# Perceiver stack on eight cores: the first cross-attention fetches its value weights before the pair loop and its output weights late, and GpSimd's context pieces wait for the clips

## The chip, the cores and the metric

The kernel runs on all 8 cores of one Trainium2 chip, one batch entry on each core, with no exchange between cores. A core has TensorE (PE, matrix products; PEld is its weight load), VectorE (DVE), ScalarE (ACT), GpSimd (POOL) and SyncE (SP), which here only issues DMAs. The metric is the device time of the slowest core in microseconds. Cores 0 to 3 are one die, cores 4 to 7 the other.

## The reference, cut to what matters

Six blocks with residual sums follow one another; the change lies in the first. Per core `latents` is 64x256 and `context` 1024x256, with 16 heads of 64.

```python
lat = layer_norm(latents, ln_lat_g, ln_lat_b)
ctx = layer_norm(context, ln_ctx_g, ln_ctx_b)
q = (lat @ Wq).reshape(b, n, HEADS, DHEAD).transpose(0, 2, 1, 3)
kv = ctx @ Wkv
k, v = jnp.split(kv, 2, axis=-1)
...
k = apply_rope(k, cos[None, None], sin[None, None])
attn = jnp.einsum('bhnd,bhsd->bhns', q, k) * scale
attn = jnp.clip(attn, -11.0, 11.0)
attn = jax.nn.softmax(attn, axis=-1)
out = jnp.einsum('bhns,bhsd->bhnd', attn, v)
out = out.transpose(0, 2, 1, 3).reshape(b, n, INNER)
return out @ Wo + bo
...
x = x + _L0_xattn_ref(_layernorm(x, axis=-1), ctx_1024, ...)
x = x + _L0_attn_ref(...)      # then the first FFN, a second
x = x + _L0_ffn_ref(...)       # cross-attention over the same context
x = x + _L1_xattn_ref(ctx_1024, _layernorm(x, axis=-1), ...)
```

## The kernel before, in words

Each engine has one program, written out by hand and run in order; semaphores tie the engines together. Nothing is planned at run time: the order in the source is the order on the engine.

**The first cross-attention** (`cross0_*`) starts with the context rows: two DMAs bring them into `raw`, VectorE normalises them, TensorE transposes them and they are split into a high and a low part (`ctxT_hi`, `ctxT_lo`), since a product is made of three matmuls (lines 74, 75 and 76). Then comes a loop over 8 pairs of heads, numbered 0 to 7. For a pair, TensorE makes the keys (12 matmuls of 128x512 into `psA`, or `psF` and `psC` for pairs 1 and 3). VectorE multiplies the keys with the sines (`ks`) and the cosines (`kc`), lines 467 and 469. The half of the rotation that needs other partitions is done by DMA: SyncE issues four copies of 128 KB from `ks` to `kr` (line 362, here "the swap"). VectorE then adds `kr` to `kc` (line 475, "the addition"), TensorE makes the scores (line 107), VectorE clips them (line 480), ScalarE takes the exponential and its high part `ph` (lines 251, 258), VectorE takes the low part `pl` (line 264, "the rest"), and TensorE sums the context rows with these weights (24 matmuls of 128x258, "the sums"). The value projection of a pair (line 311) comes two or three pairs later, since the value weights are applied after the sums. In a turn j of the loop VectorE runs: clip j, addition j+1, the two multiplications of pair j+3, rest j. TensorE runs: scores j, keys j+3, turn and values of an earlier pair, sums j-1. The keys of pair j+3 wait for the multiplications of pair j+2 from pair 5 on.

**SyncE's queue.** All transfers are issued by SyncE in the order of its program. `Stream` holds one list of 1 MB weights with their slots; each call of `k.stream.load(sp)` issues the next one. Before, the list begins `wk0, wq0, wv0, wo0, wk1, a0_qk, a0_vc, f0_w1, f0_w2`. `wk0` and `wq0` are issued at the start, and one further weight behind each swap from pair 1 on. Of these, `wv0` (slot c) is first needed by the value projection in turn 3, `wk1` (slot e) by ScalarE in turn 4 (line 709), `wo0` (slot d) at the very end of the stage (line 92), and `a0_qk` and `a0_vc` (slots f and g) by the self-attention behind it.

**GpSimd** builds the low parts of the key weights (line 378) and of the context rows (line 394, eight pieces). Behind them it applies the second cross-attention's gain and shift to the rows in `raw`, eight pieces u of a product and a sum (`ctx1_gained_pool`, lines 742 and 744), which only the end of the stage reads: TensorE turns them from turn 5 on. These pieces wait for `ctx_rows`, which is loaded behind the swap of pair 1, and for the last of the eight low parts.

The stage ends with the output projection and its residual sum (`fold_vector`, line 212, "the fold").

Of the kernel before, what the change touches and what calls it, by code (L numbers as in the profile page):

```python
# [344 lines left out]
def cross0_sync(sp, k):  # L345
    c, i = k.c0, k.i
    sp.dma_start(k.x[:, :], i.x).then_inc(k.x_loaded, 16)
    sp.dma_start(k.rows0[:, :, :], i.rows0).then_inc(k.rows0_loaded, 16)
    for part in range(2):
        tiles = slice(part * KT // 2, (part + 1) * KT // 2)  # L350
        sp.dma_start(k.raw[:, tiles, :], i.ctx.rearrange("(p k) d -> p k d", k=KT)[:, tiles, :]).then_inc(c.loaded[part], 16)
    sp.dma_start(k.tables[:, :], i.tables).then_inc(k.tables_loaded, 16)
    k.stream.load(sp)
    sp.dma_start(c.cos, i.cos).then_inc(c.angles_loaded, 16)
    sp.dma_start(c.sin, i.sin).then_inc(c.angles_loaded, 16)
    k.stream.load(sp)

    for j in range(PAIRS):
        sp.wait_ge(c.sined, j + 1)
        for quad in range(4):  # L360
            to, of = 32 * quad, 32 * (quad ^ 1)
            sp.dma_start(c.kr[j % 2][to:to + 32, :], c.ks[j % 2][of:of + 32, :]).then_inc(c.swapped[j % 2], 16)
        if j == 1:
            sp.dma_start(k.ctx_rows[:, :, :], i.ctx_rows).then_inc(k.ctx_rows_loaded[0], 16)
            sp.dma_start(k.mask8[:, :], i.mask).then_inc(k.mask_loaded[0], 16)
        if j >= 1:
            k.stream.load(sp)

    sp.wait_ge(c.scored, PAIRS)
    sp.dma_start(k.scales[:, :, :], i.f0_scales).then_inc(k.scales_loaded[0], 16)  # L370
    sp.dma_start(k.rows1[:, :, :], i.rows1).then_inc(k.rows1_loaded[0], 16)
    k.stream.load(sp, len(k.stream.order))
# [364 lines left out]
def ctx1_gained_pool(pool, k):  # L737
    c = k.p1
    pool.wait_ge(*k.ctx_rows_loaded)
    pool.wait_ge(k.c0.rows_lo, KT)  # L740
    for u in range(KT):
        pool.tensor_tensor(k.raw[:, u, :], k.raw[:, u, :], k.ctx_rows[:, 0, :], ALU.mult).then_inc(c.multiplied, 1)
        pool.wait_ge(c.multiplied, u + 1)
        pool.tensor_tensor(k.raw[:, u, :], k.raw[:, u, :], k.ctx_rows[:, 1, :], ALU.add).then_inc(c.shifted, 1)
# [843 lines left out]
def allocate(nc, sc, i):  # L1588
    sb, ps, sem, sems = sc.sb, sc.ps, sc.sem, sc.sems
    k = Names(nc=nc, i=i)  # L1590
# [31 lines left out]
              for n, u in enumerate("hl"))  # L1622
# [11 lines left out]
    c = k.c0 = Names(wkh=wkh, wkl=wkl, cos=ws[:, 0:S], sin=ws[:, S:2 * S], pr=turned[:, S:].rearrange("p (t q) -> p t q", t=KT),  # L1634
                     w=weighing(KT, 0), fold=folding(1), **sems(
        "c0", "angles_loaded var_ready std_ready normed wk_hi wk_lo turned gained turned_lo rows_hi rows_lo keys signed sined multiplied "
        "roped scored clipped"))
# [43 lines left out]
    c = k.c1 = Names(w=weighing(K9, PAIRS), n=norm_tensors(sc, "o1_norm", norms, 5, 0), **sems(  # L1681
        "c1", "latents_hi latents_lo latents_made latents_copied latents_turned latents_keyed scored masked topped topT peaked spread shifted done "
        "lifted"))
# [38 lines left out]
    for region, of, count in (("turned", turned_region, 3), ("weights", weights_region, 2), ("probs", probs_region, 3),  # L1722
# [6 lines left out]
    h = lambda layer, g, part: (f"f0_h{layer + 1}{2 * g + part}", i.f0_h[layer, g, part])  # L1729
    e1 = lambda j: (f"e1_{j}", i.e1[j])  # L1730
    k.stream = Stream(sc, slots, [
        ("wk0", i.wk0, "a", None), ("wq0", i.wq0, "b", None), ("wv0", i.wv0, "c", None), ("wo0", i.wo0, "d", None),
        ("wk1", i.wk1, "e", None), ("a0_qk", i.a0_qk, "f", None), ("a0_vc", i.a0_vc, "g", None),
        ("f0_w1", i.f0_w1, "a", (k.c0.wk_lo, 4)), ("f0_w2", i.f0_w2, "b", (k.q0.projected, 1)),
        (*h(0, 0, 0), "probs_h0", read0), (*h(0, 0, 1), "probs_h1", read0), (*h(0, 1, 0), "rows_h0", read0),
        (*h(0, 1, 1), "rows_h1", read0), (*h(1, 0, 0), "c", (k.c0.w.valued, PAIRS)), (*h(1, 0, 1), "d", (k.c0.fold.done, 1)),
# [149 lines left out]
```

## Time and profile before

| | us |
|---|---|
| median of 3 runs | 295.61 |
| lowest and highest | 294.01 and 296.01 |
| the profiled execution's own time | 296.31 |
| its span, slowest core (core 4) | 294.5 |
| spans of the eight cores | 290.5 to 294.5 |

The profile shows core 4 unless a row's group says otherwise. The span runs from the first to the last instruction of a core; the execution's own time is 1.8 us longer. PE is busy 88% of the span, DVE 58%, ACT 41% and POOL 20%, but these are averages over six stages. Times in rows count from the core's own span start.

### The profile page before, as it was taken

How to read it: one execution, taken by the hardware profiler on the slowest of the kernel's cores; microseconds unless marked ns; L12 is line 12 of the kernel's file. 1: busy time of each engine (PE TensorE's matmuls, PEld its weight loads, DVE VectorE, ACT ScalarE, POOL GpSimd, SP SyncE). 2: the span in 40 equal slices, each digit the busy share in tenths (PEclk: the TensorE clock that was granted, in tenths of full speed). 3: DMA queues.
4: the chain of work that ended last, by engine and by line, in shares of the span. 5: the costliest groups of instructions: out<-in, count | busy, mean ns of one | idle time of the engine just before them, and what ended most of it. 6: DMA issues, size and time to landing. Idle time of an engine off the chain costs nothing.

```text
span 294.5 us, 5594 instructions; the slowest of 8 cores (290.5 to 294.5 us)
## 1 busy us (share of the span) xinstructions
PE 260.5 (88%) x2292; PEld 207.2 (70%) x2292; DVE 169.8 (58%) x348; ACT 121.6 (41%) x206; POOL 58.7 (20%) x55
## 2 busy tenths in 40 slices
PE   7689895999899999897989897798987898998994
PEld 7676684899898746664657587697977776775551
DVE  2797879877743248643125388897864053466332
ACT  2183430446787538452313207244546322071210
POOL 0005999103242200000250000333330020000000
PEclk9999998989999999999999999999999999999999
DMA  6953999999723996034229600099970199100000
GB/s 90 355 179 71 164 254 232 238 228 235 195 82 109 280 295 282 1 142 179 108 105 282 284 2 0 2 287 329 320 280 0 47 292 354 61 2 0 2 0 9
DMA packets 8937, 46.94 MB, mean 159 GB/s; under 512 B 1488, under 2 KB 1744, under 8 KB 5840
## 3 DMA queue, kind: packets, MB, share of 16 engines
q1 hardware_dynamic: 8912, 46.59, 53.5%
q8 instruction: 18, 0.29, 0.4%
q14 instruction: 7, 0.06, 0.1%
HBM read 42.32 MB, written 0.07 MB: 144 GB/s over the span
## 4 chain that ended last, share of the span: by engine, by line
PE 63%; DVE 21%; issue 5%; DMA 5%; ACT 3%; SPq 1%; DVEq 0%; ACTq 0%
PE psA L1053 5%; DMA workspace<-workspace 3%; PE psE L1540 3%; PE psE L83 3%; PE psA L74 3%; PE psF L74 3%; PE psF L76 3%; PE psF L75 3%; DMA raw<-in_ctx 2%; PE psF L114 2%; PE psE L92 2%; DVE workspace L1152 2%; DVE workspace L1126 2%; PE psA L75 2%; PE psA L76 2%
## 5 line engine op out<-in xcount | busy, mean ns | idle before, releaser
L264 POOL TENSOR_TENSOR pl<-workspace,ph 128x1152 fp32r<-128x1152 f32 x5 | 13.3, 2667 | 51.0 <-ACT ph L258 51.0
L74 PE MATMUL psE<-ctx_hi,ph 128*128 128x258 f32 x68 | 20.1, 296 | 2.8 <-DVE pl L264 2.8
L74 PE MATMUL psF<-ctx_hi,ph 128*128 128x258 f32 x68 | 20.2, 296 | 0.0
L75 PE MATMUL psE<-ctx_lo,ph 128*128 128x258 f32 x68 | 19.3, 284 | 0.0
L76 PE MATMUL psE<-ctx_hi,pl 128*128 128x258 f32 x68 | 19.3, 284 | 0.0
L75 PE MATMUL psF<-ctx_lo,ph 128*128 128x258 f32 x68 | 19.2, 283 | 0.0
L76 PE MATMUL psF<-ctx_hi,pl 128*128 128x258 f32 x68 | 19.2, 282 | 0.0
L74 PEld LDWEIGHTS psE<-ctx_hi,ph 128*128 128x128 f32 x68 | 13.0, 191 | 3.6 <-DVE pl L264 3.2
L114 PEld LDWEIGHTS psA<-ident 128*128 128x128 f32 x118 | 13.7, 192 | 1.6 <-issue 1.5
L114 PE MATMUL psA<-ident 128*128 128x128 f32 x118 | 14.8, 279 | 0.0
L251 ACT ACTIVATE turned<-turned 128x1024 f32<-128x1024 f32 x8 | 8.5, 1059 | 14.2 <-DVE turned L480 14.2
L114 PE MATMUL psE<-ident 128*128 128x128 f32 x80 | 12.4, 328 | 1.5 <-POOL ident L386 1.5
L469 DVE TENSOR_TENSOR workspace<-psA,workspace 128x1024 f32<-128x1024 f32 x10 | 11.8, 1218 | 2.9 <-PE psA L76 2.9
L1152 DVE TENSOR_REDUCE workspace<-workspace 128x128 f32<-128x1152 f32 x6 | 13.2, 2209 | 0.1
L264 DVE TENSOR_TENSOR pl<-turned,ph 128x1024 fp32r<-128x1024 f32 x8 | 10.9, 1361 | 4.0 <-ACT ph L258 4.0
L114 PEld LDWEIGHTS psE<-ident 128*128 128x128 f32 x80 | 12.1, 242 | 1.5 <-POOL ident L386 1.5
L75 PEld LDWEIGHTS psE<-ctx_lo,ph 128*128 128x128 f32 x68 | 13.1, 192 | 0.0
L76 PEld LDWEIGHTS psE<-ctx_hi,pl 128*128 128x128 f32 x68 | 13.0, 192 | 0.0
L75 PEld LDWEIGHTS psF<-ctx_lo,ph 128*128 128x128 f32 x68 | 12.9, 190 | 0.0
L74 PEld LDWEIGHTS psF<-ctx_hi,ph 128*128 128x128 f32 x68 | 12.9, 190 | 0.0
L76 PEld LDWEIGHTS psF<-ctx_hi,pl 128*128 128x128 f32 x68 | 12.9, 189 | 0.0
L480 DVE TENSOR_SCALAR turned<-psB 128x1024 f32<-128x1024 f32 x8 | 9.8, 1224 | 4.4 <-PE psB L107 4.3
(440 smaller groups left out, 662.8 us busy)
## 6 DMA issues: line engine op xcount, KB each, us to landing
workspace<-workspace SPq DMA_DIRECT2D x32, 128.0 KB, 7.0
turned_e<-in_e SPq DMA_DIRECT2D x3, 768.0 KB, 9.6
probs_e<-in_e SPq DMA_DIRECT2D x3, 768.0 KB, 8.2
rows_e<-in_e SPq DMA_DIRECT2D x3, 768.0 KB, 12.8
slot_b<-in_f_w SPq DMA_DIRECT2D x2, 1024.0 KB, 9.3
probs_h<-in_f_h SPq DMA_DIRECT2D x2, 1024.0 KB, 8.5
rows_h<-in_f_h SPq DMA_DIRECT2D x2, 1024.0 KB, 14.5
weights_e<-in_e SPq DMA_DIRECT2D x2, 768.0 KB, 13.3
```

The source lines that it names most:

```text
L74: pe.matmul(out, lh, rh, start=start, stop=False)
L75: pe.matmul(out, lh, rl, start=False, stop=False)
L76: return pe.matmul(out, ll, rh, start=False, stop=stop)
L83: last = pe.matmul(to[N * h:N * h + N, 0:width], xT[:, k, :], w[:, k, h * width:(h + 1) * width], start=(k == 0), stop=(k == KD - 1))
L114: pe.matmul(bank[:, 0:P], k.ident[:, :], k.ident[:, :], start=True, stop=True)
L251: a.activation(pr, pr, ACT.Exp).then_inc(w.exped, 1)
L264: engine.tensor_tensor(w.pl[e % 2][:, 0:w.tiles, :], pr, w.ph[e % 2][:, 0:w.tiles, :].bitcast(F32), ALU.subtract).then_inc(w.rested, 1)
L469: last = v.tensor_tensor(to, k.psA[:, :], by, ALU.mult)
L480: v.tensor_scalar(c.pr.rearrange("p t (h n) -> p h t n", h=2), k.psB[:, :].rearrange("p (h t n) -> p h t n", h=2, t=KT), CLIP, -CLIP, ALU. ...
L1053: last = pe.matmul(t.sums[g][N * h:N * h + N, :], t.hT[layer % 2][:, slice_, :], w[:, s, h * F0_GROUP:(h + 1) * F0_GROUP], start=(slice_ = ...
L1152: v.tensor_reduce(c.top[:, cols], c.pr[j % 2][:, :, cols].rearrange("p k q -> p q k"), AX.X, ALU.max).then_inc(c.topped, 1)
L1540: last = pe.matmul(k.psE[N * h:N * h + N, 0:D], t.hT[j % RING][:, N * h:N * h + N], w[:, h, :], start=(j == 0), stop=(j == COUPLES - 1))
```

## The change

The stream's list takes `wo0` out of its place behind `wv0` and puts it behind `a0_vc`. SyncE issues `wv0` together with `wq0`, ahead of the loop, and the loop issues one weight behind each swap from pair 2 on instead of from pair 1 on: `wk1`, `a0_qk`, `a0_vc`, `wo0`, `f0_w1`, `f0_w2` behind the swaps of pairs 2 to 7. GpSimd's piece u of the second context's gain and shift waits for clip number 2 + u // 2, counted from 1: pieces 0 and 1 for the clip of pair 1, pieces 2 and 3 for that of pair 2, pieces 4 and 5 for pair 3, pieces 6 and 7 for pair 4. No instruction is added to an engine apart from these waits, and none is removed.

```diff
@@ cross0_sync
     sp.dma_start(c.sin, i.sin).then_inc(c.angles_loaded, 16)
-    k.stream.load(sp)
+    k.stream.load(sp, 2)
 
     for j in range(PAIRS):
@@
-        if j >= 1:
+        if j >= 2:
             k.stream.load(sp)
@@ ctx1_gained_pool
     for u in range(KT):
+        pool.wait_ge(k.c0.clipped, 2 + u // 2)
         pool.tensor_tensor(k.raw[:, u, :], k.raw[:, u, :], k.ctx_rows[:, 0, :], ALU.mult).then_inc(c.multiplied, 1)
         pool.wait_ge(c.multiplied, u + 1)
@@ allocate
-        ("wk0", i.wk0, "a", None), ("wq0", i.wq0, "b", None), ("wv0", i.wv0, "c", None), ("wo0", i.wo0, "d", None),
-        ("wk1", i.wk1, "e", None), ("a0_qk", i.a0_qk, "f", None), ("a0_vc", i.a0_vc, "g", None),
+        ("wk0", i.wk0, "a", None), ("wq0", i.wq0, "b", None), ("wv0", i.wv0, "c", None),
+        ("wk1", i.wk1, "e", None), ("a0_qk", i.a0_qk, "f", None), ("a0_vc", i.a0_vc, "g", None), ("wo0", i.wo0, "d", None),
```

SyncE's queue from the query weights to the swap of pair 2, as a piece of the difference. `workspace<-workspace` is a swap (x4) or two of them (x8), and `slot_c` holds the value weights.

```order
 L138 DMA slot_b<-in_wq 128x2048
+L138 DMA slot_c<-in_wv 128x2048
 L362 DMA workspace<-workspace 32x1024 x8
 L364 DMA ctx_rows<-in_ctx_rows 128x512
 L365 DMA mask<-in_mask 128x8
-L138 DMA slot_c<-in_wv 128x2048
-L362 DMA workspace<-workspace 32x1024 x4
-L138 DMA slot_d<-in_wo 128x2048
 L362 DMA workspace<-workspace 32x1024 x4
 L138 DMA slot_e<-in_wk 128x2048
```

The value weights left the place between `ctx_rows` and the swap of pair 2, and the output weights the place between the swaps of pairs 2 and 3.

SyncE's queue from the swap of pair 4 to the first FFN weight behind that of pair 6, again as a piece of the difference.

```order
 L362 DMA workspace<-workspace 32x1024 x4
 L138 DMA slot_g<-in_a_vc 128x2048
+L362 DMA workspace<-workspace 32x1024 x4
+L138 DMA slot_d<-in_wo 128x2048
 L362 DMA workspace<-workspace 32x1024 x4
 L138 DMA slot_a<-in_f_w 128x2048
```

`a0_vc` moved from behind the swap of pair 5 to behind that of pair 4, and the output weights came in behind that of pair 5; from the swap of pair 6 on the queue is as before.

GpSimd's low parts of the rows and the first pieces of the gain and shift, before, with the semaphores each row waits for:

```order
L394 TENSOR_TENSOR ctx_lo_50<-raw,ctx_hi_49 128x256 [waits c0_rows_hi] x8
L742 TENSOR_TENSOR raw<-raw,ctx_rows 128x256 [waits c0_rows_lo,c0_loaded0]
L744 TENSOR_TENSOR raw<-raw,ctx_rows 128x256 [waits p1_multiplied]
L742 TENSOR_TENSOR raw<-raw,ctx_rows 128x256
L744 TENSOR_TENSOR raw<-raw,ctx_rows 128x256 [waits p1_multiplied]
```

The same rows in the changed kernel, where the lines are numbered one higher:

```order
L394 TENSOR_TENSOR ctx_lo_50<-raw,ctx_hi_49 128x256 [waits c0_rows_hi] x8
L743 TENSOR_TENSOR raw<-raw,ctx_rows 128x256 [waits c0_clipped,c0_rows_lo,c0_loaded0]
L745 TENSOR_TENSOR raw<-raw,ctx_rows 128x256 [waits p1_multiplied]
L743 TENSOR_TENSOR raw<-raw,ctx_rows 128x256 [waits c0_clipped]
L745 TENSOR_TENSOR raw<-raw,ctx_rows 128x256 [waits p1_multiplied]
```

No row moved; each product has a wait on VectorE's clip in front of it. What is queued behind these pieces on GpSimd are two casts for the self-attention's masks and the low parts of the second cross-attention's keys.

## Rows read from the trace of the kernel before

**Rows 1.** Spans and mean granted TensorE clock, four of eight cores.

```profile
core 0: 290.5 us, clock 0.977
core 1: 292.5 us, clock 0.967
...
core 4: 294.5 us, clock 0.990
...
core 7: 292.0 us, clock 0.994
```

**Rows 2.** VectorE, core 4, in time: start, duration, line, tile.

```profile
30.12 1.23 DVE L475 TENSOR_TENSOR workspace<-workspace 128x1024 f32<-128x1024 f32 x1 [0.16 <-DMA workspace<-workspace]
...
39.21 1.67 DVE L264 TENSOR_TENSOR pl<-turned,ph 128x1024 fp32r<-128x1024 f32 x1
40.98 1.23 DVE L480 TENSOR_SCALAR turned<-psB 128x1024 f32<-128x1024 f32 x1
44.78 1.59 DVE L475 TENSOR_TENSOR slot_h<-slot_h,workspace 128x1024 f32<-128x1024 f32 x1 [2.58 <-DMA workspace<-workspace]
46.30 2.34 DVE L469 TENSOR_TENSOR workspace<-psA,workspace 128x1024 f32<-128x1024 f32 x2
...
99.39 0.41 DVE L212 TENSOR_TENSOR x<-x,psE 64x256 f32<-64x256 f32 x1 [4.44 <-PE psE L92]
```

**Rows 3.** TensorE, core 4: scores of pair 2, first matmul of keys 5.

```profile
46.43 1.16 PE L107 MATMUL psB<-qd,slot_h 64*64 64x64 f32 x64 [2.31 <-DVE slot_h L475]
48.70 0.80 PE L74 MATMUL psA<-ctxT_hi,wk_hi 128*128 128x512 f32 x1 [1.10 <-DVE workspace L469]
```

**Rows 4.** Core 4 by stretch: busy us by engine, clock, DMA share, GB/s.

```profile
20.00:22.00 2.00, 2.00 (x10) 1.62 (x10) 1.93 (x6) 1.97 (x3) 0.00 (x0) 1.00 0.03 8
48.00:50.00 2.00, 1.30 (x3) 1.11 (x4) 2.00 (x2) 0.00 (x0) 1.92 (x3) 0.66 1.03 227
50.00:52.00 2.00, 2.00 (x6) 1.52 (x6) 1.65 (x4) 0.78 (x2) 1.92 (x4) 0.50 1.05 289
```

**Rows 5.** SyncE, core 4: the queue around the swap of pair 2.

```profile
32.04 0.43 SPq L138 DMA_DIRECT2D slot_c<-in_wv  x1
33.18 3.36 SPq L362 DMA_DIRECT2D workspace<-workspace  x4
```

**Rows 6.** DMA issues, core 4: size and us from issue to landing.

```profile
slot_b<-in_wq SPq DMA_DIRECT2D x1, 1024.0 KB, 13.4
slot_c<-in_wv SPq DMA_DIRECT2D x1, 1024.0 KB, 9.8
slot_d<-in_wo SPq DMA_DIRECT2D x1, 1024.0 KB, 12.8
```

**Rows 7.** GpSimd, core 4: first product and sum of the gained rows.

```profile
35.96 1.53 POOL L742 TENSOR_TENSOR raw<-raw,ctx_rows 128x256 f32<-128x256 f32 x1
37.56 0.72 POOL L744 TENSOR_TENSOR raw<-raw,ctx_rows 128x256 f32<-128x256 f32 x1
```

**Rows 8.** VectorE, core 1: additions of pairs 0 and 2.

```profile
30.98 1.22 DVE L475 TENSOR_TENSOR workspace<-workspace 128x1024 f32<-128x1024 f32 x1 [0.16 <-DMA workspace<-workspace]
...
43.61 1.34 DVE L475 TENSOR_TENSOR slot_h<-slot_h,workspace 128x1024 f32<-128x1024 f32 x1 [0.52 <-DMA workspace<-workspace]
```

**Rows 9.** Core 1, a stretch of the loop: columns as in rows 4.

```profile
60.00:70.00 10.00, 10.00 (x118) 9.07 (x116) 7.24 (x8) 4.78 (x8) 1.29 (x1) 0.81 0.87 239
```

**Rows 10.** VectorE, core 7: addition 0, addition 2, clips 3 and 5, fold.

```profile
30.75 1.23 DVE L475 TENSOR_TENSOR workspace<-workspace 128x1024 f32<-128x1024 f32 x1 [0.16 <-DMA workspace<-workspace]
...
44.66 1.56 DVE L475 TENSOR_TENSOR slot_h<-slot_h,workspace 128x1024 f32<-128x1024 f32 x1 [1.80 <-DMA workspace<-workspace]
...
56.04 1.22 DVE L480 TENSOR_SCALAR turned<-psB 128x1024 f32<-128x1024 f32 x1
...
71.01 1.22 DVE L480 TENSOR_SCALAR turned<-psB 128x1024 f32<-128x1024 f32 x1 [0.95 <-PE psB L107]
...
96.88 0.41 DVE L212 TENSOR_TENSOR x<-x,psE 64x256 f32<-64x256 f32 x1 [4.43 <-PE psE L92]
```

## The prediction

> **What bounds the kernel now.** I read the spans of all cores first, since the metric is the slowest of eight, then VectorE in order of time through the first stage, and then the other engines at the places where VectorE waits. The spans lie between 290.5 and 294.5 us [rows 1]. The fold that closes the first stage starts at 99.39 on core 4 and at 96.88 on core 7; to the ends of their spans it is 195.1 us on both (294.5 - 99.39 and 292.0 - 96.88) [rows 1, 2, 10]. What comes behind the first stage costs the same everywhere, so the cores differ only by what happens ahead of the fold, and what the change takes off there comes off the total.
>
> Ahead of the fold there are two terms. The first is the start: the addition of pair 0 starts at 30.12 on core 4, 30.98 on core 1 and 30.75 on core 7 [rows 2, 8, 10]. The second is the loop. On core 4, VectorE ends the clip of pair 1 at 42.2 (40.98 and 1.23), and the addition of pair 2 starts at 44.78 after 2.58 us of waiting for a DMA, the swap [rows 2]. Nothing else is ready: the scores of pair 2 start at 46.43 after 2.31 us of idling, and the keys of pair 5, which need the multiplications that follow the addition, at 48.70 after 1.10 more [rows 3]. Then TensorE's clock has fallen: 0.66 in the stretch from 48 to 50 and 0.50, which is 1.2 of 2.4 GHz, from 50 to 52 [rows 4]. The fall came behind those idle stretches.
>
> Why the swap is late is in SyncE's queue. The 1 MB of value weights is issued at 32.04, the four copies of the swap begin at 33.18 and take 3.36 us to issue, and the output weights follow. The value weights take 9.8 us to land, the output weights 12.8 [rows 5, 6]. The 16 DMA engines are full (share 1.03 to 1.05 from 48 to 52), while they stood idle at 0.03 from 20 to 22 [rows 4]. So this wait is contention in a loop that has 1.5 MB a pair to move, right behind a hole in which nothing moved.
>
> Behind this place the loop belongs to TensorE. On core 7 the clips of pairs 3 and 5 are 14.97 us apart, 7.5 a pair (71.01 - 56.04), and the clip of pair 5 waits 0.95 for the scores [rows 10]. A gain at pair 2 can only be kept because it moves the whole TensorE row forward. From the clip of pair 5 to the fold core 7 needs 25.9 us (96.88 - 71.01).
>
> **Value weights early.** The transfer keeps its 1 MB and its 0.43 us of issue [rows 5], now behind the query weights. The query weights were landed 13.4 us after their issue, and from 20 to 22 the engines did nothing [rows 4, 6]; the value weights fill the hole and land ahead of the first swap. Nothing waits for SyncE there, so the issue costs nothing; without the hole it would stand in front of the first swap and cost the start up to its own landing time, 9.8 us. I take 0, since the hole is long and the consumers of the start's last transfers come after it. Both ends go into the range.
>
> **Swap of pair 2 without a weight ahead.** Only `ctx_rows` and the swap itself remain. The wait of 2.58 us goes on core 4, 1.80 on core 7, but only 0.52 on core 1 [rows 2, 8, 10]. What is late next is VectorE itself: the addition starts as the clip ends.
>
> **One weight fewer in the queue.** From pair 2 on there is still one weight behind each swap, so the rate is as before (1.5 MB a pair; at the 227 GB/s of these rows [rows 4] that is 6.9 us against the pair's 7.5), but the backlog starts a weight smaller. The later swaps should land before their clips. `wk1` and the two self-attention weights come earlier by one swap; the output weights are issued behind the swap of pair 5, more than 30 us ahead of the fold, and need some 13 us to land [rows 6]. These moves cost nothing.
>
> **GpSimd tied to the clips.** Its first product took 1.53 us, the sum behind it 0.72 [rows 7], and VectorE's operations with two inputs grew at the same time: an addition takes 1.23 undisturbed and 1.59 beside GpSimd, and the rest of pair 0 took 1.67 [rows 2]. With the pieces held back until the clip of pair 1, VectorE has the stretch ahead of that clip to itself. It runs without a break there, so this is on the path: 0.3 for the addition of pair 1 and 0.5 for the rest, 0.8 us together. Its bounds are 0 (if the low parts of the rows, which still run there, block just as much) and 1.0. The addition of pair 2 stays disturbed, since the first two pieces are released with it; it keeps its 1.59. The additions of pairs 4 and 5 become disturbed, 0.36 each (1.59 - 1.23), beside TensorE's longer row, so they cost 0. The last pieces start with the clip of pair 4 and take at most 2 x (1.53 + 0.72) = 4.5 us; TensorE turns these rows only behind the sums of pair 4, most of two pairs of 7.5 us later.
>
> The Trainium skill ("SBUF — State Buffer", section "SBUF: two separate sides") says that GpSimd and a VectorE operation with two SBUF inputs hold their shared ports as an exclusive lock, the loser blocking fully. By that rule a release at the clip puts each pair of pieces against exactly the addition, and pair 2's could pay a whole product, 0.72, where I take 0.36; the trace's 1.59 speaks for the smaller number, and the sum would be 0.4 us less.
>
> **The clock.** Without the idle 2.31 us the clock should not fall. From 48.7 to 52 it cost 1.3 x 0.5 + 2 x 0.5 = 1.65 us of TensorE time on core 4 [rows 3, 4].
>
> **The sum by core.** Core 4: 2.6 + 0.8 + 1.65 = 5.05, a span of 289.4. Core 7: 1.8 + 0.8 = 2.6, 289.4. Core 1 has the latest start and nearly no wait: 0.5 + 0.5 = 1.0 (of the 0.8 I count 0.5, as its TensorE runs at a reduced clock and hides part), 291.5. So the slowest core changes: core 1 takes over from core 4, and the span falls from 294.5 to 291.5, by 3.0 us. As a cross-check from the start: 30.98, plus 15.1 to the keys of pair 5 (42.2 - 0.8 - 30.12 = 11.3 to the clip's end, 1.5 for the addition, 2.3 for the multiplications [rows 2]), plus 7.0 to the end of the scores of pair 3 (a pair's 7.5 less the value projection, which starts a turn later), plus two pairs of 7.5, plus 25.9 and 195.1, is 289.1 at the full clock. Core 1 ran at 0.81 from 60 to 70 [rows 9]; over 10 us of a TensorE row that is 1.9 us, so 291.0. The two agree to 0.5.
>
> The profiled execution took 296.31, 0.7 above the median of 295.61. Taking the 3.0 off the median gives **292.6 us**.
>
> **Rivals.** (1) The full gain: no core with a late start is held at 0.81. Then the slowest is 289.2 to 289.8 instead of 291.5, and the time 290.7. For it: core 7 started only 0.2 before core 1 and lost nothing to the clock (0.994) [rows 1]. Against it: core 1's die ran at 0.81.
>
> (2) The reduced clock spreads over the loop. On core 1 the clock is 0.81 with PE busy all 10 us [rows 9], between the two levels of 1.2 and 2.4 GHz, and a loop without holes may keep it longer. Held from pair 2's scores to 60, some 12 us more, it costs 12 x (1/0.81 - 1) = 2.8 us on core 1, which eats the gain: 295.4. Against it: core 7 went through the same loop behind pair 2 without a gap and its mean clock is 0.994 [rows 1]. The Trainium skill ("TensorE: Matmul & The Clock Gate", section "What's actually happening") says that a current limiter takes a whole die to 13/16 when several of its cores run dense matmuls, and holds it while the load lasts. Read strictly, that rule gives this rival; the 0.81 agrees, its lasting for only part of the loop does not.
>
> (3) The wait comes back at a later swap: the engines are full and the faster loop asks for the next swap sooner. Pair 3 or 4 then waits 1 to 2 us in place of pair 2, the clock dips less, and 1.2 of the 3.0 is left: 294.4. Against it: 6.9 us of transfers in 7.5, and some 3 us between an addition and the scores that need it.
>
> (4) Slower: the value weights join the start-up burst. The context rows are still landing when they are issued, and the VectorE chain of the start runs without slack from their landing. If the engines served both in turn, every core's start would move. It decides from 3.0 us of delay; the whole 9.8 us [rows 6] is the far end, and 4 to 5 would give 297. Against it: the rows are issued some 5 us ahead, and four other transfers already stand between.
>
> **How the numbers follow.** Chances: forecast 0.50, full gain 0.20, reduced clock 0.18, wait comes back 0.06, slower 0.06. A measurement of this kernel can tell about 1% (3 us) from no change, and that is 292.65: the forecast lies on the line, so a little over half of its 0.50 counts as faster, and all of rival 1. Faster 0.48, same 0.46 (the forecast's other part, rivals 2 and 3), slower 0.06. The range runs from 290.4 (rival 1 with GpSimd's 1.0) to 295.3 (just short of rival 2's centre), which leaves out rival 4, half of rival 2 and the tail of rival 1.
>
> **What would show it.** The addition of pair 2 starts within 0.2 us of the end of the clip of pair 1 on every core; the keys of pair 5 about 15.1 us after the addition of pair 0; no 0.50 clock between 46 and 54; the rest of pair 0 at 1.2 to 1.3; the start no later than 31.0 on any core; 195.1 behind the fold; the slowest core on the die at 0.81. I am wrong if the start moves, if the swaps of pairs 3 to 5 are waited for by more than 2 us, or if the clock stays reduced from pair 2 on.

## The result, and the profile after

The changed kernel takes 291.52 us, the median of 4 runs (291.03 to 296.09); the kernel before took 295.6 (294.01 to 296.01) beside it. The ratio is 0.9851, 95% interval 0.9804 to 0.9899: 1.5% faster, with the whole interval on the side of faster. Medians are over all executions of a kernel, while ratios leave out those that lie over 1.5% above the kernel's fastest or in which one die ran longer at a lower clock (up to 323 us at a mean of 0.81, in the kernel before and in "not early" below alike), the one of 296.09 us among them. The prediction was 292.6, range 290.4 to 295.3.

The profiled execution is the one of 296.09 us, in which one core, 3, was disturbed; the lines below are therefore read on cores 1, 4 and 7, and core 3 is looked at by itself. Spans and mean clock of each core answer to [rows 1]:

```profile
core 1: 287.0 us, clock 0.999
...
core 3: 294.3 us, clock 0.994
core 4: 288.2 us, clock 0.998
...
core 7: 288.1 us, clock 0.994
```

Seven cores lie between 286.9 and 289.0 us, where they lay between 290.5 and 294.5. Next VectorE on core 4, in the columns of [rows 2]:

```profile
29.55 1.24 DVE L475 TENSOR_TENSOR workspace<-workspace 128x1024 f32<-128x1024 f32 x1
...
38.67 1.21 DVE L264 TENSOR_TENSOR pl<-turned,ph 128x1024 fp32r<-128x1024 f32 x1
39.99 1.23 DVE L480 TENSOR_SCALAR turned<-psB 128x1024 f32<-128x1024 f32 x1
41.13 1.22 DVE L475 TENSOR_TENSOR slot_h<-slot_h,workspace 128x1024 f32<-128x1024 f32 x1
42.26 2.35 DVE L469 TENSOR_TENSOR workspace<-psA,workspace 128x1024 f32<-128x1024 f32 x2
44.53 1.22 DVE L264 TENSOR_TENSOR pl<-turned,ph 128x1024 fp32r<-128x1024 f32 x1
...
93.05 0.41 DVE L212 TENSOR_TENSOR x<-x,psE 64x256 f32<-64x256 f32 x1 [4.45 <-PE psE L92]
```

The clip of pair 1 ends at 41.22 and the addition of pair 2 starts at 41.13 (consecutive rows of VectorE overlap by about 0.1 us in this view): the wait of 2.58 us is gone, and nothing has taken its place. The rest of pair 0 takes 1.21 instead of 1.67. The addition of pair 2 takes 1.22 instead of 1.59, where the prediction had kept 1.59. From the start of the addition of pair 0 ("the start") to the fold it is 63.5 us instead of 69.3, and from the fold to the end of the span 195.15, as before. TensorE at the same place, against [rows 3]:

```profile
43.33 1.16 PE L107 MATMUL psB<-qd,slot_h 64*64 64x64 f32 x64
44.67 0.50 PE L74 MATMUL psA<-ctxT_hi,wk_hi 128*128 128x512 f32 x1 [0.17 <-DVE workspace L469]
```

The scores of pair 2 follow without idling, the keys of pair 5 after 0.17 us instead of 1.10, and they begin 15.12 us behind the start (44.67 - 29.55). The stretches of [rows 4]:

```profile
20.00:22.00 2.00, 2.00 (x10) 1.46 (x8) 1.93 (x5) 1.97 (x3) 0.00 (x0) 1.00 0.87 299
48.00:50.00 2.00, 2.00 (x19) 2.00 (x18) 2.00 (x3) 1.91 (x4) 1.92 (x3) 1.00 0.86 274
50.00:52.00 2.00, 2.00 (x73) 1.80 (x72) 1.68 (x3) 0.30 (x2) 1.92 (x2) 1.00 0.96 328
```

The hole in the transfers from 20 to 22 us is filled (DMA share 0.87 instead of 0.03), and the granted clock is 1.00, the level of 2.4 GHz, where it was 0.66 and 0.50. SyncE's queue on core 4, for [rows 5]:

```profile
7.65 0.70 SPq L138 DMA_DIRECT2D slot_c<-in_wv  x1
...
32.65 2.41 SPq L362 DMA_DIRECT2D workspace<-workspace  x4
35.11 0.58 SPq L138 DMA_DIRECT2D slot_e<-in_wk  x1
```

Ahead of the swap of pair 2 stands no weight any more, and its four copies are issued in 2.41 us instead of 3.36. The landing times of [rows 6], on core 4:

```profile
workspace<-workspace SPq DMA_DIRECT2D x32, 128.0 KB, 2.5
...
slot_c<-in_wv SPq DMA_DIRECT2D x1, 1024.0 KB, 15.5
...
slot_d<-in_wo SPq DMA_DIRECT2D x1, 1024.0 KB, 7.9
```

The value weights land at 23.2 us (7.65 + 15.5), 2 us ahead of the issue of the first swap at 25.34. The first line is the median of the 32 copies of the eight swaps, 2.5 us. In the kernel before it was 7.0:

```profile
workspace<-workspace SPq DMA_DIRECT2D x32, 128.0 KB, 7.0
```

On core 4 the issue of the swap of pair 2 ended 6.4 us behind the start before (36.54 - 30.12) and ends 5.5 us behind it now (35.06 - 29.55). That is 0.9 us of the 2.58 us of waiting at most, and "empty place only" below shows that even this is not the cause; the wait is a slower landing. That the landing was slower because the weight and the copies shared full DMA engines is argued from the DMA share of 1.02 to 1.08 between 38 and 46 us, not shown by itself. GpSimd's first product, for [rows 7], and the sum of the second piece:

```profile
41.39 1.56 POOL L743 TENSOR_TENSOR raw<-raw,ctx_rows 128x256 f32<-128x256 f32 x1 [6.11 <-DVE turned L480]
...
44.53 1.82 POOL L745 TENSOR_TENSOR raw<-raw,ctx_rows 128x256 f32<-128x256 f32 x1
```

The first product starts 5.4 us later than before, behind the clip. Core 1, additions of pairs 0 and 2, for [rows 8]:

```profile
28.31 1.25 DVE L475 TENSOR_TENSOR workspace<-workspace 128x1024 f32<-128x1024 f32 x1
...
39.88 1.22 DVE L475 TENSOR_TENSOR slot_h<-slot_h,workspace 128x1024 f32<-128x1024 f32 x1
```

and its stretch of [rows 9]:

```profile
60.00:70.00 10.00, 10.00 (x141) 9.38 (x143) 7.87 (x8) 7.00 (x13) 7.60 (x7) 1.00 0.75 235
```

The clock is 1.00 where it was 0.81, with PE as busy as before. Core 7, for [rows 10]:

```profile
29.47 1.25 DVE L475 TENSOR_TENSOR workspace<-workspace 128x1024 f32<-128x1024 f32 x1
...
41.06 1.22 DVE L475 TENSOR_TENSOR slot_h<-slot_h,workspace 128x1024 f32<-128x1024 f32 x1
...
51.93 1.23 DVE L480 TENSOR_SCALAR turned<-psB 128x1024 f32<-128x1024 f32 x1 [0.32 <-PE psB L107]
...
67.10 1.23 DVE L480 TENSOR_SCALAR turned<-psB 128x1024 f32<-128x1024 f32 x1 [0.95 <-PE psB L107]
...
92.96 0.41 DVE L212 TENSOR_TENSOR x<-x,psE 64x256 f32<-64x256 f32 x1 [4.44 <-PE psE L92]
```

The clips of pairs 3 and 5 are 15.17 us apart (14.97 before), and from the clip of pair 5 to the fold it is 25.86 (25.9 before). The row behind the changed place is the old one, moved forward.

**The disturbed core.** On core 3 the loop takes 68.8 us. Its VectorE:

```profile
48.13 1.65 DVE L475 TENSOR_TENSOR workspace<-workspace 128x1024 f32<-128x1024 f32 x1 [0.25 <-DMA workspace<-workspace]
...
55.63 1.59 DVE L475 TENSOR_TENSOR workspace<-workspace 128x1024 f32<-128x1024 f32 x1 [1.12 <-DMA workspace<-workspace]
...
64.05 1.68 DVE L475 TENSOR_TENSOR slot_h<-slot_h,workspace 128x1024 f32<-128x1024 f32 x1 [1.04 <-DMA workspace<-workspace]
...
67.92 3.42 DVE L264 TENSOR_TENSOR pl<-turned,ph 128x1024 fp32r<-128x1024 f32 x1
```

Here the swaps of pairs 3, 4 and 5 came late, by 0.25, 1.12 and 1.04 us, and each of these additions took 1.6 to 1.7 us instead of 1.22. Behind them the rest of pair 4 took 3.42 us instead of 1.22. GpSimd on the same core tells why:

```profile
47.96 0.74 POOL L743 TENSOR_TENSOR raw<-raw,ctx_rows 128x256 f32<-128x256 f32 x1 [0.81 <-DVE turned L480]
...
67.90 2.36 POOL L722 TENSOR_TENSOR wk_lo<-slot_e,wk_hi 128x1024 fp32r<-128x1024 f32 x1
```

A piece released by the clip started at 47.96, while VectorE still waited for the swap; the addition began 0.17 us behind it. At 67.90 GpSimd began the low parts of the next keys, 2.36 us, and the rest of pair 4 began 0.02 us behind it. TensorE then stood still and its clock fell:

```profile
68.00:72.00 4.00, 1.39 (x68) 1.11 (x66) 3.97 (x3) 0.47 (x1) 2.26 (x1) 1.00 0.94 237
72.00:74.00 2.00, 2.00 (x11) 2.00 (x12) 1.80 (x2) 1.20 (x2) 0.00 (x0) 0.59 0.94 354
74.00:76.00 2.00, 2.00 (x12) 2.00 (x11) 1.06 (x1) 1.93 (x5) 0.00 (x0) 0.56 0.09 31
```

PE is busy 1.39 of 4 us, and then runs at 0.59 and 0.56. Waits (2.4), longer additions (1.3) and the long rest (2.2) make 5.9 us gross, of the 5.3 by which this loop is longer (68.8 - 63.5); the low clock and slack elsewhere go with and against it. TensorE also stood 1.15 us within the scores of pair 4 here, waiting for nothing that the profile shows; VectorE's wait for the next swap hides that. So a late swap costs more in the changed kernel than its own wait, once it comes: the clip has already let GpSimd go.

### The profile page after: what moved, and what is told of

It is laid out like the page before. It is cut to its first block, busy times and chain, and to the rows that moved or that the text cites. A ratio compares the mean times of both kernels' runs of the same rounds, so it can differ in the third digit from the quotient of the medians.

```text
span 294.3 us, 5594 instructions; the slowest of 8 cores (286.9 to 294.3 us)
## 1 busy us (share of the span) xinstructions
PE 259.8 (88%) x2292; PEld 206.9 (70%) x2292; DVE 170.8 (58%) x348; ACT 121.5 (41%) x206; POOL 59.0 (20%) x55
## 4 chain that ended last, share of the span: by engine, by line
PE 56%; DVE 24%; DMA 9%; issue 6%; ACT 2%; SPq 2%; DVEq 0%; ACTq 0%
DMA workspace<-workspace 7%; PE psA L1054 5%; PE psE L1541 3%; PE psE L83 3%; DMA raw<-in_ctx 2%; PE psF L114 2%; PE psE L92 2%; DVE workspace L1153 2%; DVE workspace L1127 2%; PE psA L1272 2%; PE psA L1527 2%; PE psF L74 2%; PE psF L76 2%; PE psF L75 2%; PE psB L74 2%
## 5 line engine op out<-in xcount | busy, mean ns | idle before, releaser
L74 PE MATMUL psE<-ctx_hi,ph 128*128 128x258 f32 x68 | 20.7, 304 | 2.8 <-DVE pl L264 2.8
L74 PEld LDWEIGHTS psE<-ctx_hi,ph 128*128 128x128 f32 x68 | 13.6, 200 | 3.3 <-DVE pl L264 3.2
L264 DVE TENSOR_TENSOR pl<-turned,ph 128x1024 fp32r<-128x1024 f32 x8 | 12.1, 1510 | 4.4 <-ACT ph L258 4.4
```

The lines of the kernel that those rows point to most:

```text
L74: pe.matmul(out, lh, rh, start=start, stop=False)
L264: engine.tensor_tensor(w.pl[e % 2][:, 0:w.tiles, :], pr, w.ph[e % 2][:, 0:w.tiles, :].bitcast(F32), ALU.subtract).then_inc(w.rested, 1)
```

## The experiments

"T0" is the start of the addition of pair 0, "loop" is the time from T0 to the fold; both are of the profiled execution. Times are medians of all runs of a kernel; each ratio is to runs of the kernel before on the same chip, whose medians were 295.6 to 296.4. The tail behind the fold was 195.0 to 195.2 us on every core of every kernel.

| kernel | time | ratio to before, interval | T0, 8 cores | loop, 8 cores |
|---|---|---|---|---|
| before | 295.61 | | 28.0 to 31.0 | 66.1 to 69.9 |
| changed | 291.52 | 0.9851 (0.9804 to 0.9899) | 28.2 to 30.3 | 63.4 to 63.6, one 68.8 |
| queue only | 291.38 | 0.9875 (0.9823 to 0.9926) | 27.9 to 29.9 | 63.9 to 64.0 |
| ties only | 296.49 | 1.0041 (1.0000 to 1.0083) | 28.4 to 30.6 | 65.2 to 71.0 |
| empty place only | 292.23 | 0.9896 (0.9853 to 0.9938) | 27.9 to 31.2 | 63.9 to 64.0 |
| weight behind swap 1 | 296.27 | 1.0008 (0.9974 to 1.0043) | 28.1 to 31.3 | 63.5 to 72.0 |
| not early | 291.03 | 0.9838 (0.9780 to 0.9895) | 28.2 to 30.1 | 63.5 |
| output weights at their old place | 290.97 | 0.9835 (0.9783 to 0.9887) | 27.8 to 29.9 | 63.4 to 63.5, one 65.1 |
| value weights ahead of the rows | 295.05 | 1.0007 (0.9961 to 1.0054) | 31.8 to 34.1 | 63.4 to 63.7 |
| two weights early | 290.97 | 0.9847 (0.9807 to 0.9887) | 28.5 to 30.7 | 62.9 to 64.3 |
| tied to additions | 291.36 | 0.9856 (0.9805 to 0.9907) | 27.6 to 30.2 | 63.4 to 63.5, one 65.1 |
| tied to additions, small rows later | 290.37 | 0.9819 (0.9775 to 0.9864) | 27.5 to 30.0 | 63.4 to 63.5 |

**Queue only.** The changed kernel without GpSimd's waits:

```diff
-        pool.wait_ge(k.c0.clipped, 2 + u // 2)
```

> The changed queue of SyncE without GpSimd's waits on the clips. If the queue carries the change (theory A: the value weights ahead of the swap of pair 2 were the cost), the addition of pair 2 starts as the clip of pair 1 ends on nearly all cores, the loop from the addition of pair 0 to the fold takes 64 us, and the time is 3 to 4 us under the kernel before, within 0.7 us of the changed kernel (about 292). If GpSimd carries it (theory B: the pieces that block VectorE were the cost), the time stays within 1.5 us of the kernel before. By both, the rest of pair 0 is back at 1.67 us and the clip of pair 1 starts 10.9 us behind the addition of pair 0 instead of 10.4.

No addition waited, no clock fell, and the loop was 63.9 to 64.0 us. The clip of pair 1 started 10.9 us behind T0 on each core, as in the kernel before, and the rest of pair 0 took 1.67. The queue alone carries the change to within half a microsecond of the loop (63.9 to 64.0 against 63.5); the two times, 291.38 and 291.52, do not resolve that.

**Ties only.** The kernel before with GpSimd's waits:

```diff
+        pool.wait_ge(k.c0.clipped, 2 + u // 2)
```

> GpSimd's waits on the clips with the old queue. Theory A: the clip of pair 1 comes 0.4 us earlier, but the addition of pair 2 waits for the same swap, so the wait grows from 2.6 to about 3.0 us and the time stays within 1 us of the kernel before (about 295). Theory B: most of the 4 us is there, about 292.

VectorE on core 0, rest of pair 0 and addition of pair 2:

```profile
39.23 1.21 DVE L264 TENSOR_TENSOR pl<-turned,ph 128x1024 fp32r<-128x1024 f32 x1
...
44.81 1.25 DVE L475 TENSOR_TENSOR slot_h<-slot_h,workspace 128x1024 f32<-128x1024 f32 x1 [3.04 <-DMA workspace<-workspace]
```

The rest of pair 0 is short and the clip of pair 1 starts at T0 + 10.4, and then the addition waits 3.04 us. The waits were 1.66 to 3.18 on the eight cores, and the time 296.49: what VectorE wins ahead of the swap it waits for at the swap. The 0.45 us is only worth something where the swap is in time.

**Empty place only.** The kernel before, its list and first fetch unchanged, but no weight behind the swap of pair 1. Each weight then comes one swap later:

```diff
-        if j >= 1:
+        if j >= 2:
```

> The kernel before with one edit: no weight behind the swap of pair 1, so that each weight of the old list goes out one swap later. No early fetch, output weights still second, no waits on GpSimd. Theory A (the place ahead of the swap of pair 2 is the whole cost): as the run with the new queue alone, 291 to 292, 4 to 5 us under the kernel before, loop 64 us, clip of pair 1 at 10.9. If the early fetch or the late output weights matter (theory D), at least 1 us slower than that.

VectorE on core 4:

```profile
38.65 1.68 DVE L264 TENSOR_TENSOR pl<-turned,ph 128x1024 fp32r<-128x1024 f32 x1
...
41.59 1.24 DVE L475 TENSOR_TENSOR slot_h<-slot_h,workspace 128x1024 f32<-128x1024 f32 x1
```

The addition of pair 2 follows the clip (40.44 and 1.23) without a wait, on all eight cores; the rest of pair 0 is still disturbed, 1.68. The four copies of its swap are issued from 32.61 in 3.31 us here, so the issue ends 6.4 us behind T0 (29.56) as in the kernel before, and still nothing waits. The loop is 63.9 to 64.0, that of "queue only". One comparison of a number in the source carries the queue's gain, without an early fetch and without a new order of the list.

**Weight behind swap 1.** The changed kernel with early value weights, but the next weight (`wk1`) in the place ahead of the swap of pair 2:

```diff
-        if j >= 2:
+        if j >= 1:
```

> The changed kernel, but with one weight behind every swap from pair 1 on again: the value weights still go early, and the second cross-attention's key weights stand ahead of the swap of pair 2. Theory A: the addition of pair 2 waits 2 to 3 us again and the time is about 295. If it is the total of bytes in the loop that counts and not the place (theory C), it lands near 292 to 293, since the loop holds one weight fewer than before until its end.

SyncE on core 4:

```profile
33.24 0.43 SPq L138 DMA_DIRECT2D slot_e<-in_wk  x1
34.40 3.36 SPq L362 DMA_DIRECT2D workspace<-workspace  x4
```

VectorE on core 4, the addition of pair 2:

```profile
45.39 1.23 DVE L475 TENSOR_TENSOR slot_h<-slot_h,workspace 128x1024 f32<-128x1024 f32 x1 [2.46 <-DMA workspace<-workspace]
```

and the stretches behind it:

```profile
48.00:50.00 2.00, 1.06 (x4) 0.81 (x4) 2.00 (x3) 0.00 (x0) 0.00 (x0) 0.86 1.08 256
50.00:52.00 2.00, 2.00 (x6) 1.61 (x5) 1.93 (x4) 1.09 (x2) 0.57 (x1) 0.50 1.01 328
```

The old picture is back in each part: a weight of 0.43 us of issue, the four copies in 3.36 us, a wait of 2.46, TensorE busy 1.06 of 2 us, a clock of 0.86 and then 0.50, half of full speed (1.2 GHz). Seven cores waited 1.35 to 3.55 us. Core 6 had no wait, and its loop was 63.5, its span 286.7: it is the wait, and not the number of weights fetched, that costs. The loop issues the same six weights as in the changed kernel, each one swap earlier. The gain of the change is wholly lost, 1.0008. Together with "empty place only" it is shown from both sides that the place ahead of the swap of pair 2 decides. With that place filled, one weight more is also on its way at every later swap; no run fills the one and empties the other.

**Not early.** The changed kernel, the value weights not fetched ahead of the loop but behind the swap of pair 2, each later weight one swap later:

```diff
-    k.stream.load(sp, 2)
+    k.stream.load(sp)
```

> The changed kernel without the early fetch: the value weights are issued behind the swap of pair 2, every later weight one swap later, the last one behind the loop. Theory A says that only the empty place ahead of the swap of pair 2 counts: the addition of pair 2 does not wait, the loop takes 63.5 to 64 us, and the time is that of the changed kernel (291.5 to 292). If the early fetch counts by itself (theory D), it is slower than the changed kernel by 1 us or more, by later swaps or by weights that come too late behind the loop.

The value weights on core 4:

```profile
slot_c<-in_wv SPq DMA_DIRECT2D x1, 1024.0 KB, 5.7
```

They land in 5.7 us, the loop is 63.5 on all cores, no addition of pair 2 waits, and the time is 291.03. The early fetch brings nothing that can be measured. It is free, not useful.

**Output weights at their old place.** The changed kernel with `wo0` again behind the swap of pair 2:

```diff
-        ..., ("wv0", i.wv0, "c", None),
+        ..., ("wv0", i.wv0, "c", None), ("wo0", i.wo0, "d", None),
         ("wk1", i.wk1, "e", None), ("a0_qk", i.a0_qk, "f", None), ("a0_vc", i.a0_vc, "g", None),
```

> The changed kernel with the output weights back at their place of before (behind the swap of pair 2); the value weights stay early and the place ahead of that swap stays empty. Theory 'only the empty place counts': nothing changes against the changed kernel, loop 63.5, no wait at any addition, time 290.7 to 291.6. Rival 'what is late in the list counts': wk1, needed by ScalarE in turn 4, comes a swap later and the self-attention's weights too, and the loop or the part behind the fold grows by 0.5 us or more: loop 64 or a tail over 195.6, time 292 or more.

The time is 290.97 and the tail 195.1 to 195.2; seven loops are 63.4 or 63.5. Which weight stands behind which swap is worth nothing here. The eighth loop, on core 1, was 65.1. Its swap of pair 4 came 0.21 us late and the addition took 1.69 us, but most of the 1.6 us lies on TensorE:

```profile
59.34 0.33 PE L107 MATMUL psB<-qd,workspace 64*64 64x64 f32 x3 [1.23 <-issue]
```

With 61 of the 64 matmuls of the scores of pair 4 done, TensorE stood for 1.23 us and waited for nothing that the profile shows. The clip of pair 4 then waited 2.47 us instead of 0.95. What held TensorE stays open.

**Value weights ahead of the rows.** The fetch is early by one further step: in front of the context rows, the first load of the kernel that VectorE needs.

```diff
@@ list
-        ("wk0", i.wk0, "a", None), ("wq0", i.wq0, "b", None), ("wv0", i.wv0, "c", None),
+        ("wv0", i.wv0, "c", None), ("wk0", i.wk0, "a", None), ("wq0", i.wq0, "b", None),
@@ cross0_sync, ahead of the two DMAs of the context rows
+    k.stream.load(sp)
@@ behind the cosines and sines
-    k.stream.load(sp, 2)
+    k.stream.load(sp)
```

> The changed kernel with the value weights issued ahead of the context rows instead of behind the query weights. It prices the early fetch at its worst place: 1 MB at 130 to 400 GB/s ahead of the rows moves the whole start by 2.6 to 8 us, so 294 to 299, with the loop itself still 63.5 us. If the engines serve all issued transfers in turn, so that the place in the queue hardly counts, it costs under 1.5 us.

VectorE's first reads of the rows on core 4 (duration shortest/median/longest in ns, then the first and the last start in us), in this kernel:

```profile
L418 DVE BATCH_NORM_STATS2 c_stats<-raw x8: 410/414/428, 12.3 to 17.4; 128x6 f32<-128x256 f32 x8
```

and in the changed kernel:

```profile
L417 DVE BATCH_NORM_STATS2 c_stats<-raw x8: 409/410/428, 8.5 to 13.5; 128x6 f32<-128x256 f32 x8
```

The first read moves from 8.5 to 12.3 us, by 3.8, and T0 on core 4 from 29.55 to 33.97. The loop stays at 63.5. The time of 295.05 is that of the kernel before: the start pays back all that the loop has won. This is the mechanism of the prediction's fourth rival, at a place where it does occur.

**Two weights early.** The other end of the hole: `wk1` is fetched early too, and the places behind the swaps of pairs 1 and 2 both stay empty.

```diff
-    k.stream.load(sp, 2)
+    k.stream.load(sp, 3)
-        if j >= 2:
+        if j >= 3:
```

> The changed kernel with two weights fetched early (values, then the second cross-attention's keys) and none behind the swap of pair 2 as well, so the swaps of pairs 2 and 3 both have nothing ahead. If late swaps in later pairs still make the slowest core now and then, fewer cores lie above 289.5 us and the median falls by up to 1 us, to 290.5 to 291. If the second early weight runs into the first swap instead, the addition of pair 0 waits for its swap, the start moves by 1 to 2 us on cores whose rows land early, and the time is 291.5 or more.

VectorE and one stretch on core 3:

```profile
30.43 1.41 DVE L475 TENSOR_TENSOR workspace<-workspace 128x1024 f32<-128x1024 f32 x1 [2.57 <-DMA workspace<-workspace]
```

```profile
32.00:36.00 4.00, 4.00 (x70) 3.45 (x71) 4.00 (x4) 0.74 (x1) 1.71 (x3) 0.57 0.32 73
```

The second weight took 21.2 us to land there and still ran when the first swap was issued: the addition of pair 0 waited 2.57 us on core 3, 0.75 on core 5 and 1.64 on core 6, and on core 3 the clock fell to 0.57. These three cores would have started early, at 27.8 to 28.0 (30.43 - 2.57 on core 3), so that no start is later than 30.7 and the slowest span is 289.6; the time is that of the changed kernel. The hole has room for one weight of 1 MB; with two the first swap begins to pay.

**Tied to additions.** GpSimd's pieces are released by the addition that follows the clip:

```diff
-        pool.wait_ge(k.c0.clipped, 2 + u // 2)
+        pool.wait_ge(k.c0.roped, 3 + u // 2)
```

> The changed kernel, with one difference: GpSimd's piece u waits for addition number 3 + u // 2 (that of pair 2 for pieces 0 and 1) instead of the clip ahead of it, so that no released piece can stand against an addition with two SBUF inputs. It separates the two edits of the run before, whose other edit moved half of the context rows. Theory 'the start makes it': the start is as in the changed kernel (28.2 to 30.3 us), the loop 63.5, spans 287 to 289, time 290.7 to 291.5; the 1 us of the run before came from the earlier rows. Rival 'the ties make it': the rests of pairs 1 to 4 or the additions get shorter, the loop is under 63.3 and the time 290.4 or less. On both, no core shows the pattern in which GpSimd's piece starts ahead of the addition and stretches it to 1.65.

The time is 291.36, the loop 63.4 or 63.5 on seven cores; the pieces now touch the rests of pairs 1, 3 and 4 (1.3 to 1.4 us instead of 1.22), and the addition of pair 6 takes 2.0 us instead of 1.8 beside the low parts of the next keys, which costs the loop nothing. On core 3 the later swaps were late, as on core 3 of the changed kernel:

```profile
48.04 1.23 DVE L475 TENSOR_TENSOR workspace<-workspace 128x1024 f32<-128x1024 f32 x1 [1.00 <-DMA workspace<-workspace]
...
55.33 1.22 DVE L475 TENSOR_TENSOR workspace<-workspace 128x1024 f32<-128x1024 f32 x1 [1.34 <-DMA workspace<-workspace]
```

The waits for the swaps of pairs 3, 4 and 5 are of the same size (1.00, 1.34 and 0.73 us), but each of these additions takes 1.22 or 1.23 us where it took 1.59 to 1.68, no rest takes 3.42, and the loop is 65.1 instead of 68.8. So the late swap comes from the DMA side, and the stretched additions came from the ties to the clips. Core 7 of "ties only" has the same pattern as core 3 of the changed kernel: late swaps, additions of 1.74 and 1.53 us at pairs 4 and 5, a rest of pair 4 of 3.43, and a loop of 71.0. That the tie makes the difference of 3.7 us between the two loops of 65.1 and 68.8 is likely, not shown: it is one core in each.

**Tied to additions, small rows later.** The same, and one transfer of the start, 192 KB of rows that stood in front of the context rows in the queue, is issued behind `wk0`:

```diff
-    sp.dma_start(k.rows0[:, :, :], i.rows0).then_inc(k.rows0_loaded, 16)
     ... the context rows, the tables, wk0
+    sp.dma_start(k.rows0[:, :, :], i.rows0).then_inc(k.rows0_loaded, 16)
```

> Two edits on the changed kernel. The 192 KB of normalisation rows go out behind the key weights instead of ahead of the context rows, and GpSimd's pieces wait for the addition that follows the clip instead of for the clip. If the start sets the slowest core now, the addition of pair 0 comes 0.6 to 1.5 us earlier on all cores and the time is 290 to 291. If the landing of the context rows is set by the sharing of memory among the cores and not by the queue ahead of them, the start stays and the time is 291 to 291.5. The normalisation rows are read at 20 us, so they cost nothing by either.

VectorE's first reads of the context rows on core 4:

```profile
L417 DVE BATCH_NORM_STATS2 c_stats<-raw x8: 409/414/427, 6.9 to 12.0; 128x6 f32<-128x256 f32 x8
```

They begin 1.6 us earlier than in the changed kernel (6.9 against 8.5), and T0 on core 4 is 27.93 instead of 29.55, the same 1.6. Over the cores the mean T0 is 28.5, against 28.9 to 29.4 in the six other kernels with the empty place and no weight moved into the start beyond the changed kernel's. The time of 290.37 is the lowest of all kernels; that it beats the changed kernel is not resolved by the two intervals (0.9775 to 0.9864 and 0.9804 to 0.9899). The core spans behind the ratios say more: the 48 of this kernel have a median of 287.0 us and none is over 288.9, where the median is 288.3 in "tied to additions" and 288.5 in the changed kernel. So it is the transfer moved, and not the tie, that brings the last microsecond.

## Why the prediction came out as it did

**What bounds the kernel: right.** 195.1 us behind the fold held on all cores and all kernels, so each difference could be read from T0 and the loop.

**The wait at the swap of pair 2: right,** and the largest term. It went on all eight cores, the addition starts with the end of the clip, and "weight behind swap 1" and "empty place only" switch it on and off alone. The prediction left out that the later swaps were late too: on core 0 before, the waits at pairs 3 to 7 add up to 4.4 us (0.28, 1.02, 1.22, 0.25 and 1.67) beside 0.97 at pair 2, and in the changed kernel that core waits at none. Whether those waits went with the first one or with the backlog no run separates.

**Value weights early at 0: right in size.** They landed 2 us ahead of the first swap, and T0 did not move. "Value weights ahead of the rows" and "two weights early" show how near the two edges are on either side. That the place can be left empty without the early fetch ("not early") the prediction did not see.

**The backlog one weight smaller: right, with few exceptions.** In the seven kernels with the empty place and the start's queue not overfilled, three of 56 loops were longer than 64.2 us (68.8, 65.1 and 65.1). In two of them, core 3 of the changed kernel and of "tied to additions", later swaps were late; this is the third rival, at one core in some executions, and it costs nothing in the median. The third, core 1 of "output weights at their old place", lost its time to TensorE's stop in the scores of pair 4. All three show such a stop (1.15, 1.07 and 1.23 us), and no core of the kernel before does.

**GpSimd, 0.8 us: nearly double the size.** 0.45 us was measured. The rest of pair 0 gave 0.46 (1.67 to 1.21), as predicted, and the clip of pair 1 starts at T0 + 10.4 instead of 10.9. The 0.3 of the addition of pair 1 did not come: it takes 1.55 us (1.56 before), since GpSimd's low parts of the rows run beside it, the reason that the prediction named for its lower bound. In its place the addition of pair 2 lost its disturbance, 1.59 to 1.22, which it was to keep, and the additions of pairs 4 and 5, which were to be disturbed, take 1.22 too. The stretched piece was GpSimd's, 1.56 for a product that takes 0.74 alone. The prediction drew the wrong conclusion on who loses: VectorE's addition starts 0.26 us ahead of the piece that its clip releases (41.13 against 41.39). The Trainium skill ("SBUF — State Buffer", section "SBUF: two separate sides") has the shared ports as an exclusive lock that goes to whichever of the two starts first, while the other blocks fully. These rows agree with it.

**The fall to half clock: right.** It went with the wait, and came back with the wait in "ties only" and "weight behind swap 1".

**The sum by core: the step that was mis-sized is the reduced clock on core 1.** By core the loops were to be 64.2 on core 4, 63.5 on core 7 and 65.3 on core 1; they are 63.5 on each. On core 7 the sum fits (1.80 for the wait, 0.46 for the rest, 0.34 for the addition of pair 2); core 4 is 0.7 off, and the trace of before has 0.81 there too, from 64 to 68 us, which the prediction did not count; core 1 is 1.8 us off, and that is the 1.9 us that the prediction left it for running at 0.81 over 10 us. In the trace of before the level stood on cores 0 to 5, on core 1 from 34 to 48 and from 58 to 74 us. In the changed kernel and in all ten experiments it stands in no loop of any core, not even in the two kernels that wait as before (296.49 and 296.27 us). So it came with that execution and not with the loop, as far as one trace of before and eleven others can tell, and what set it off there stays open; that core 1 would take over as slowest therefore fell, and the full gain, the first rival with 290.7 (here 291.52), is what happened. The cross-check from the start, 289.1 at the full clock for a T0 of 30.98, is 0.5 short: a start of 30.98 with 63.5 and 195.1 gives 289.6. Its error lies behind the keys of pair 5: 22.5 us to the clip of pair 5 (67.17 - 44.67) instead of 22.0.

**The reduced clock spreading (second rival) and the slower case (fourth): did not occur.** In the changed kernel seven of eight cores run the loop in 2.6 to 6.4 us less, and PE is busy 10.00 of 10 us on core 1 at 1.00. The Trainium skill ("TensorE: Matmul & The Clock Gate", section "Seeing it yourself", where this rule stands, and not the section that the prediction names) ties a clock of 13/16, or 0.81, to three cores of a die in dense matmuls. These rows speak against taking it as a cost of a denser loop.

**The time.** 295.61 less 3.0 gave 292.6. The slowest undisturbed core of this execution is at 289.0, and 291.03 to 291.68 were the times of the other three, so the gain in the median is 4.1.

## What to carry to other kernels

Where a small copy gates the critical engine and shares a queue with megabyte loads, leave the place ahead of the one copy that has no slack empty; here that one position was worth more than the order of all the others and the number of weights in the loop. A prefetch into a hole of the transfers is only as safe as its two edges: the last load that the start waits for, and the first small copy behind the hole. A clock level seen in one profiled execution is priced as a case with a chance, and not as a term of the sum, until a second execution shows it.

## What the runs showed of the hardware

**Which of GpSimd and VectorE is stretched goes by which starts first, with a blind spot of some 0.02 us.** With VectorE first by 0.26 us its addition took 1.22 us and GpSimd's product 1.56; with GpSimd first by 0.17 us the product took 0.74 and the addition 1.65. Within 0.02 us the start times in the trace do not tell: on core 3 GpSimd's operation of 2.36 us stands 0.02 us ahead of VectorE's rest, which took 3.42 instead of 1.22, and on core 4 both start at 44.53, where the rest of pair 1 took 1.22 and GpSimd's sum 1.82. In "queue only" on core 0 GpSimd's sum stands 0.02 us ahead and was still the one stretched, to 1.82. The one that is stretched pays up to the other's whole operation (3.42 - 1.22 = 2.20 of 2.36), so a long GpSimd operation is a danger beside short ones of VectorE.

**Four copies of 128 KB behind a load of 1 MB** came 1.35 to 3.55 us later than VectorE needed them on seven of eight cores in "weight behind swap 1", and 0.52 to 2.95 us later on all eight of the kernel before, while with the place empty those of pair 2 were late on none of 72. The size of the wait varied by 2 us between cores with the same program.

**The clock fell to its lower level behind stretches in which TensorE stood.** In "ties only" it did so on the two cores whose addition of pair 2 had waited 3.04 and 3.18 us, in "weight behind swap 1" on four (2.46, 3.18, 3.50 and 3.55 us), and behind the long rests of 3.42 and 3.43 us on core 3 of the changed kernel and core 7 of "ties only". On core 1 of "weight behind swap 1" it fell behind a stop of TensorE of 3.42 us in the scores of pair 4. The size of the wait alone doesn't settle it: on core 3 of the kernel before, 2.57 us left the clock at 1.00.

**TensorE stopped within the scores of pair 4 on six cores,** each time with 61 of 64 matmuls done and nothing that the profile shows to wait for: 1.15 us on core 3 of the changed kernel, 0.94 on core 7 of "ties only", 3.42 and 0.97 on cores 1 and 3 of "weight behind swap 1", 1.23 on core 1 of "output weights at their old place" and 1.07 on core 3 of "tied to additions". Each of these cores also had a late swap at pair 3 or 4. The cause is not shown.
